# Indirect transfers of a routed feed-forward layer: when landings are looked for, when slots are numbered, a loop written out, and a bias moved from VectorE to ScalarE

## The chip, the core and the metric

The kernel runs on one core of a Trainium2 chip. The metric is the device time of one execution in microseconds. The core has five engines with a queue of instructions each: PE (TensorE, matrix products and transposes into PSUM), DVE (VectorE), ACT (ScalarE), POOL (GpSimd) and SP (SyncE, here only DMA issues and waits). They run side by side and wait for each other through semaphores. An indirect DMA takes the row numbers of its destination from a tile; here POOL issues all of them, 128 rows each.

## The reference

```python
x = x + _L0_conv_ref(_ln_c(x), L0_conv_W, L0_conv_b)   # mixing by channel and by pixel
t = _to_tokens(x)                                       # 16384 tokens of 64 channels
t = t + _L0_ffn_ref(_ln_t(t), gate_w, gate_b, w1, b1, w2, b2)
x = _from_tokens(t, x)

# in _L0_ffn_ref: E = 8 experts, C = 2560 places each
idx = jnp.argmax(probs, axis=-1)
pos = (jnp.cumsum(one_hot, axis=0) * one_hot).sum(-1).astype(jnp.int32) - 1
kept = pos < C
buf = jnp.zeros((E, C, D)).at[idx, pos_safe].set(x, mode='drop')
hmid = jax.nn.relu(jnp.einsum('ecd,edf->ecf', buf, w1) + b1[:, None, :])
ybuf = jnp.einsum('ecf,efd->ecd', hmid, w2) + b2[:, None, :]
y_tok = ybuf[idx, pos_g] * (prb * kept)[:, None]
y = jnp.nan_to_num(y, nan=0.0, posinf=10000.0, neginf=-10000.0)
```

Each token goes to one expert and gets a place there in the order of the tokens. With these inputs the eight experts are chosen by 941, 559, 7729, 1256, 2512, 2424, 646 and 317 tokens.

## The kernel before

**First stage, turns.** The input is taken in 8 groups of 2 images (`NG` = 8), each as 16 columns of 128 tokens. `a_turn` (one function for each of PE, ACT and DVE) normalises and mixes group i and finishes group i-1: turn 0 has no group behind it, turn 8 none in front. `each_turn` writes turns 0 to 2 and 7 and 8 out, and runs 3 to 6 in a loop of two passes of two turns (L347). In a turn DVE does in this order: `normalise`, `root_back`, `choose` (logits, best expert), `number` (a running count), `fill_rows` (the token's row), then `mix_in` (L821 to L834, the mixture) and `place_rows` (L851 to L863, the slot number of each token), then `add_x` and `square_next`. Turns 1 and 2 have `place_rows` ahead of `mix_in`. Turn 8 has no mixture.

**Dispatch.** When DVE has written `slots` (L863) and `rows` of a group, POOL issues 16 indirect DMAs (L463) that write the rows to their slots in `slot_rows` in DRAM. `dispatch` goes through the same `each_turn`, so groups 0, 1, 6 and 7 are straight code and groups 2 to 5 a loop. When all 128 are issued, a marker (L470) lets PE go on, and POOL's sequencer reads how many tokens each expert got (L474). When all have landed, SP loads the slots back, unit by unit.

**Second stage, units.** A unit is four tiles of 128 places of one expert. The list goes through the experts for places 0 to 511, then again for the next 512, and so on; the first unit is cut into two of two tiles, which makes 41 units, 0 to 40. For each, PE turns the tiles, multiplies up (L1113), ACT applies bias and relu (L614), PE multiplies down (L1126), ACT copies to `yT` (L624), PE turns back, DVE adds the second bias (L910), multiplies with the token's probability (L915), replaces values that aren't finite (L922 to L930) and so writes a slot of the ring `ys` (12 slots). PE, ACT and DVE do all 41 units.

**Scatter.** POOL sends a unit with four indirect DMAs (L495, one per tile) from its ring slot to the tokens' rows in `token_out`. For each pair of tiles it compares the expert's count with the pair's first place (`pool.If`, L506) and skips the pair if nobody stands there. With the counts above, 94 transfers are sent; units 16 to 18, 23 to 26, 28, 31 to 34, 36, 39 and 40 send none. Before a unit's comparisons POOL waits until DVE has written it (`y_done`), sent or not. Behind a unit's transfers comes `landed` (L483): it waits until the transfers of the unit `LAG` = 2 back have landed, and only then tells DVE that this ring slot is free (`y_free`). DVE waits for `y_free` of unit n-12 before it writes unit n. The instructions of the sequencer (waits, comparisons, `landed`) run ahead of the transfers, which queue up.

**Tail.** When the slots of all 41 units are free, SP loads `token_out` in 8 parts; PE turns them, DVE adds the first residual, ACT's queue stores.

## Time and profile before

| | |
|---|---|
| three timed runs | 386.69, 386.80, 390.92 us, median 386.8 |
| the profiled execution | 389.54 us, span from first to last instruction 387.7 us |
| mean granted TensorE clock | 0.744 of full speed |
| PE busy | 250.6 us, 65% |
| DVE busy | 251.8 us, 65% |
| POOL busy | 227.3 us, 59%: 128.0 us in the 128 dispatches, 97.2 us in the 94 scatters |
| ACT busy | 144.1 us, 37% |

No engine is busy for more than two thirds of the span, so what decides is which waits end last in each stage. A row of the timeline gives the start, the duration and, in brackets, how long the engine had been idle and what ended that. "issue" means that the profile shows nothing that it waited for. A q behind an engine's name is its sequencer.

### The profile page before, as it was taken

The page shows a single profiled execution, that of the slowest core. Times are in us where ns is not written, and L with a number is a line of the kernel's source. Part 1 is how long each engine was busy: PE and PEld are TensorE (multiplying, and loading weights), DVE is VectorE, ACT ScalarE, POOL GpSimd, SP SyncE. Part 2 cuts the span into 40 slices and gives each one's busy share as a digit, 9 for nine tenths or more (in the row PEclk, how much of TensorE's full clock was granted, in tenths as well). Part 3 has the DMA queues.
Part 4 walks back from the last instruction along what each step waited for, and adds up shares of the span by engine and source line. Part 5 has one row for each costly group of instructions (what it writes and reads, how often), then busy time and mean ns, then how long its engine had stood idle before and what let it go on. Part 6 is the DMA issues. An engine that isn't in the chain of part 4 may idle for free.

```text
span 387.7 us, 5108 instructions
## 1 busy us (share of the span) xinstructions
PE 250.6 (65%) x1516; PEld 181.4 (47%) x1516; DVE 251.8 (65%) x682; ACT 144.1 (37%) x270; POOL 227.3 (59%) x229
## 2 busy tenths in 40 slices
PE   8679676666664976443002899999996798700171
PEld 6566575555664775442000455555553454400160
DVE  4879788696969687837100149999985797950081
ACT  2463524425171615131000357676664465500000
POOL 0101777757777776777675037777777575757200
PEclk9685656666666556656555699999999999965596
DMA  7998020201900000000000688981000000000398
GB/s 201 417 411 323 24 82 23 82 18 43 217 15 14 13 15 12 14 17 13 13 14 16 91 129 134 141 131 40 14 24 29 15 25 19 28 17 22 149 365 361
DMA packets 60250, 36.20 MB, mean 93 GB/s; under 512 B 50187, under 2 KB 52812, under 8 KB 60226
## 3 DMA queue, kind: packets, MB, share of 16 engines
q1 hardware_dynamic: 50786, 25.71, 25.5%
q0 software_dynamic: 7104, 5.87, 5.2%
q10 hardware_dynamic: 2336, 4.33, 2.9%
q8 instruction: 11, 0.18, 0.2%
q14 instruction: 13, 0.11, 0.1%
HBM read 16.23 MB, written 21.20 MB: 97 GB/s over the span
## 4 chain that ended last, share of the span: by engine, by line
POOL 24%; DVE 23%; issue 20%; PE 18%; DMA 7%; ACT 4%; POOLq 2%; SPq 1%; ACTq 0%; DVEq 0%
POOL token_out L495 14%; POOL slot_rows L463 10%; PE psD L1058 5%; DMA x_all<-token_out 3%; DMA token_out<-ys_all,meta_all 2%; DVE squares L711 2%; DVE mix L829 2%; DVE mix L834 2%; PE psM L1012 2%; PE psD L1126 2%; DVE rows L808 2%; DVE x L840 2%; DMA pix<-in_x_dram 1%; PE psX L1113 1%; PE psT L1050 1%
## 5 line engine op out<-in xcount | busy, mean ns | idle before, releaser
L463 POOL DMA_INDIRECT slot_rows<-rows,slots x128 | 128.0, 1000 | 65.7 <-issue 40.1
L495 POOL DMA_INDIRECT token_out<-ys_all,meta_all x94 | 97.2, 1034 | 54.1 <-issue 34.9
L1126 PE MATMUL psD<-hid,w_all 128*64 128x256 f32 (+1 forms) x328 | 44.1, 390 | 9.5 <-DVE with_b L910 7.8
L910 DVE TENSOR_TENSOR with_b<-psD,b_all 128x256 f32<-128x256 f32 (+1 forms) x41 | 17.0, 415 | 50.0 <-PE psD L1136 36.7
L711 DVE TENSOR_REDUCE squares<-sq 128x16 f32<-128x1024 f32 x16 | 19.4, 1215 | 26.7 <-ACT sq L581 26.1
L1058 PE MATMUL psD<-kc,x1T 128*128 128x128 f32 x128 | 28.2, 409 | 7.2 <-ACT x1T L574 6.5
L624 ACT COPY yT<-psD 128x256 f32<-128x256 f32 (+1 forms) x41 | 15.1, 368 | 47.0 <-PE psD L1126 47.0
L1126 PEld LDWEIGHTS psD<-hid,w_all 128*64 128x64 f32 x328 | 20.4, 138 | 24.7 <-ACT hid L614 10.5
L1058 PEld LDWEIGHTS psD<-kc,x1T 128*128 128x128 f32 x128 | 26.1, 311 | 10.0 <-ACT x1T L574 5.1
L614 ACT ACTIVATE hid<-psX,b_cols 128x512 f32<-128x512 f32 (+1 forms) x42 | 26.3, 682 | 1.4 <-PE psX L1113 1.4
L979 PE MATMUL psC<-kc,x_all 128*128 128x128 f32 x112 | 26.0, 426 | 0.0
L614 ACT ACTIVATE hid<-psC,b_cols 128x512 f32<-128x512 f32 (+1 forms) x40 | 25.0, 682 | 0.8 <-PE psC L1113 0.8
L979 PEld LDWEIGHTS psC<-kc,x_all 128*128 128x128 f32 x112 | 24.2, 328 | 0.2 <-issue 0.2
L1113 PE MATMUL psX<-xT,w_all 64*128 64x256 f32 (+1 forms) x168 | 23.9, 404 | 0.4 <-ACT xT L607 0.4
L1050 PE MATMUL psT<-kc,x 128*128 128x128 f32 x32 | 8.0, 400 | 23.9 <-DVE x L840 23.9
L528 ACT ACTIVATE sq<-psC 128x1024 f32<-128x1024 f32 x8 | 8.2, 1024 | 40.0 <-PE psX L986 36.4
L1113 PE MATMUL psC<-xT,w_all 64*128 64x256 f32 (+1 forms) x160 | 22.3, 397 | 0.5 <-ACT xT L607 0.5
L966 PE MATMUL psX<-ident_b 128*128 128x512 bf16 x8 | 3.6, 631 | 28.6 <-POOL pool_mark L470 28.6
L607 ACT COPY xT<-psT 128x256 f32<-128x256 f32 (+1 forms) x21 | 7.9, 377 | 33.9 <-PE psT L1096 33.9
L1012 PEld LDWEIGHTS psM<-cgw,x1T 128*128 128x128 f32 x128 | 18.4, 229 | 4.0 <-issue 4.0
L1171 PE MATMUL psX<-kc,x_in 128*128 128x128 f32 x8 | 2.0, 428 | 27.6 <-DMA x_in<-token_out 27.6
L1113 PEld LDWEIGHTS psX<-xT,w_all 64*128 64x128 f32 x168 | 14.7, 192 | 9.3 <-issue 8.4
(165 smaller groups left out, 510.6 us busy)
## 6 DMA issues: line engine op xcount, KB each, us to landing
slot_rows<-x_all SPq DMA_DIRECT2D x8, 660.0 KB, 8.0
x_all<-slot_rows SPq DMA_DIRECT2D x39, 128.0 KB, 2.8
x_in<-in_x_dram SPq DMA_DIRECT2D x8, 512.0 KB, 4.1
token_out<-zero_row SPq DMA_DIRECT2D x8, 512.0 KB, 10.7
slot_rows<-rows,slots POOLq DMA_INDIRECT x128
x_all<-token_out SPq DMA_DIRECT2D x4, 512.0 KB, 8.5
w_all<-in_L_ffn_w_dram SPq DMA_DIRECT2D x3, 512.0 KB, 9.1
token_out<-ys_all,meta_all POOLq DMA_INDIRECT x94, 2.2
```

What stands on the lines that cost most here:

```text
L463: pool.indirect_dma_start(out=slot_rows, out_offset=bass.IndirectOffsetOnAxis(ap=slots[G.u][:, s:s + 1], axis=0), in_=rows[G.u][:, s, :], ...
L495: pool.indirect_dma_start(out=token_out, out_offset=bass.IndirectOffsetOnAxis(ap=ids[:, i, 1:2], axis=0), in_=ys[b][:, i, :], in_offset=No ...
L614: last = nc.scalar.activation(hid[w][:, half, :, 0:tiles // 2 * P], (psX, psC)[w][:].rearrange("p (a h n) -> p h a n", a=2, h=2)[:, half, ...
L624: nc.scalar.copy(yT[w][:, 0:tiles // 2 * P], psD[:, 512 * w:512 * w + tiles // 2 * P]).then_inc(yT_done, 1)
L711: nc.vector.tensor_reduce(squares[norm][:], (sq1, sq2)[norm][:], AX.X, ALU.add).then_inc(squares_summed[norm], 1)
L910: nc.vector.tensor_tensor(with_b2[:, 0:count, :], psD[:, 512 * w + 2 * P:512 * w + 2 * P + count * C].rearrange("p (i c) -> p i c", c=C), ...
L979: last = nc.tensor.matmul(psC[:, t * P:(t + 1) * P], pixels(G)[:, t, :], centre, start=True, stop=True)
L1012: last = nc.tensor.matmul(p_log[:, t * 2 * E:(t + 1) * 2 * E], x1T[:, t * P:(t + 1) * P], cgw[:], start=True, stop=True)
L1050: last = nc.tensor.transpose((psT, psM)[2 * t // TT][:, t % (TT // 2) * P:(t % (TT // 2) + 1) * P], x1[:, 2 * t:2 * t + 2, :].rearrange("p ...
L1058: last = nc.tensor.matmul(psD[:, t * P:(t + 1) * P], x1T[:, t * P:(t + 1) * P], centre, start=True, stop=True)
L1113: last = nc.tensor.matmul((psX, psC)[w][:, to:to + tiles // 2 * P], w1_all[rows_a, e, half * P:(half + 1) * P], xT[w][rows_a, 0:tiles // 2 ...
L1126: last = nc.tensor.matmul(psD[a * C:(a + 1) * C, 512 * w:512 * w + tiles // 2 * P], w2_all[:, e, half, :], hid[w][:, half, a, 0:tiles // 2 ...
```

## The change

Four edits, joined:

- `LAG` goes from 2 to 6. The wait for `y_done` moves from ahead of the comparisons into `scatter`, so a skipped unit doesn't wait for DVE. Since a slot of a skipped unit can now be called free before PE has turned it, SP loads the second half of the tail, which overwrites such tiles, only when PE has turned the last unit.
- `place_rows` stands ahead of `mix_in` in every turn.
- POOL's dispatch no longer uses the loop: all 8 groups are written out.
- The second bias is loaded as rows beside the first (three times eight rows of 128, b2 twice side by side), turned with it by PE, and added by ACT as the bias column of an activation where the copy to `yT` was. DVE multiplies from PSUM straight into the ring slot. The broadcast load of b2 to all partitions is gone.

```diff
-LAG = 2
+LAG = 6
@@ sync
-            sp.dma_start(b1_rows[:], b1.rearrange("e (h f) -> (e h) f", h=2)).then_inc(weights_in, 16)
+            sp.dma_start(b_rows[0:2 * E, :], b1.rearrange("e (h f) -> (e h) f", h=2)).then_inc(weights_in, 16)
+            for a in range(2):
+                sp.dma_start(b_rows[2 * E:, a * C:(a + 1) * C], b2).then_inc(weights_in, 16)
...
-            sp.dma_start(b2_all[:].rearrange("p e c -> p (e c)"),
-                         b2.rearrange("e c -> (e c)").partition_broadcast(P)).then_inc(b2_in, 16)
...
             sp.wait_ge(y_free, len(UNITS))
-            for b in range(YG):
+            for b in range(YG // 2):
+                load_y(b, b)
+
+            sp.wait_ge(step_mm, slots_turned(len(UNITS) - 1))
+            for b in range(YG // 2, YG):
                 load_y(b, b)
@@ gpsimd
-            each_turn(pool, dispatch)
+            for g in range(NG):
+                dispatch(Turn(0, g + 1))
...
-                pool.wait_ge(y_done, n + 1)
-                start(scattering)
 
                 def scatter(tiles):
+                    pool.wait_ge(y_done, n + 1)
+                    start(scattering)
                     for i in tiles:
@@ scalar
-                nc.scalar.copy(yT[w][:, 0:tiles // 2 * P], psD[:, 512 * w:512 * w + tiles // 2 * P]).then_inc(yT_done, 1)
+                nc.scalar.activation(yT[w][:, 0:tiles // 2 * P], psD[:, 512 * w:512 * w + tiles // 2 * P], ACT.Identity,
+                                     bias=b_cols[:, 2 * E + e:2 * E + e + 1]).then_inc(yT_done, 1)
@@ vector
-                if first:
                     place_rows()
                 if T.front:
                     mix_in()
-                if T.back and not first:
-                    place_rows()
...
-                    with_b2[:, 0:count, :],
+                    ys[b][:, 0:count, :],
                     psD[:, 512 * w + 2 * P:512 * w + 2 * P + count * C].rearrange("p (i c) -> p i c", c=C),
-                    b2_all[:, e:e + 1, :].to_broadcast([P, count, C]), ALU.add).then_inc(y_read, 1)
+                    meta_all[:, e, tiles, 0:1].to_broadcast([P, count, C]), ALU.mult).then_inc(y_read, 1)
                 dve.wait_ge(y_read, n + 1)
-                st.wait(st.done(nc.vector.tensor_tensor(
-                    ys[b][:, 0:count, :], with_b2[:, 0:count, :],
-                    meta_all[:, e, tiles, 0:1].to_broadcast([P, count, C]), ALU.mult)))
```

On DVE, in a turn of the loop, from the end of `fill_rows` to the slots, the order before (`mix` is the mixture, `start` to `slots` are `place_rows`; line numbers are those of the kernel before):

```order
L816 RECIPROCAL rows<-den 128x16
L821 TENSOR_TENSOR sf_all<-psT,kc 128x64
L825 TENSOR_REDUCE sf<-sf_all 128x2x8
...
L829 TENSOR_TENSOR mix<-cf_all,sf 128x1024
...
L834 TENSOR_TENSOR mix<-mix,xn 128x1024
...
L851 TENSOR_TENSOR start<-psM,carry 128x16
...
L858 TENSOR_REDUCE rank<-own 128x2x8
...
L860 SCALAR_TENSOR_TENSOR slot_f<-pick,rank 128x16
```

The same place in the changed kernel, with its own line numbers:

```order
L819 RECIPROCAL rows<-den 128x16
L854 TENSOR_TENSOR start<-psM,carry 128x16
...
L858 TENSOR_TENSOR place<-run,start 128x128
...
L861 TENSOR_REDUCE rank<-own 128x2x8
...
L866 SCALAR_TENSOR_TENSOR slots<-slot_f,over 128x16
L824 TENSOR_TENSOR sf_all<-psT,kc 128x64
L828 TENSOR_REDUCE sf<-sf_all 128x2x8
...
L832 TENSOR_TENSOR mix<-cf_all,sf 128x1024
```

The slot numbers no longer have the two operations on 1024 columns ahead of them. On POOL, the whole dispatch before, up to the marker (`DMA slot_rows` are the transfers, x32 two groups):

```order
L463 DMA slot_rows<-rows,slots 20480x66 x32
L347 UNCONDITIONAL_BRANCH
L347 ISA
L463 DMA slot_rows<-rows,slots 20480x66 x16
L458 REGISTER_ALU
L463 DMA slot_rows<-rows,slots 20480x66 x16
L347 REGISTER_ALU
L347 COMPARE_AND_BRANCH
L463 DMA slot_rows<-rows,slots 20480x66 x32
L470 MEMSET pool_mark 128x1
```

And in the changed kernel:

```order
L441 TENSOR_TENSOR ys_all<-cf_col,kc 64x896
L464 DMA slot_rows<-rows,slots 20480x66 x128
L472 MEMSET pool_mark 128x1
L476 TENSOR_LOAD counts_held
L476 ISA x2
```

The loop's branch is gone, and with it the step from the loop's end to the straight code of groups 6 and 7.

## Rows read from the trace of the kernel before

**Rows 1.** The page's part 4: the chain that ended last, by engine.

```profile
POOL 24%; DVE 23%; issue 20%; PE 18%; DMA 7%; ACT 4%; POOLq 2%; SPq 1%; ACTq 0%; DVEq 0%
```

**Rows 2.** Waits of POOL: us in total, times, longest us.

```profile
POOL slot_rows L463 <- DVE slots L863: 25.4, 3, 20.6
```

**Rows 3.** Timeline of POOL in the dispatch: start us, us, line, [idle before <-what ended it].

```profile
59.21 1.72 POOL L463 DMA_INDIRECT slot_rows<-rows,slots  x1 [0.72 <-issue]
...
83.27 0.98 POOL L463 DMA_INDIRECT slot_rows<-rows,slots  x1 [3.04 <-DVE slots L863]
...
147.57 0.98 POOL L463 DMA_INDIRECT slot_rows<-rows,slots  x1 [1.74 <-DVE slots L863]
...
189.06 0.98 POOL L463 DMA_INDIRECT slot_rows<-rows,slots  x1 [0.30 <-issue]
...
191.74 0.99 POOL L463 DMA_INDIRECT slot_rows<-rows,slots  x1 [1.70 <-issue]
...
209.72 0.98 POOL L463 DMA_INDIRECT slot_rows<-rows,slots  x1 [0.30 <-issue]
```

**Rows 4.** Timeline of DVE: group 1's mixture, then turn 3, last turn 8.

```profile
58.85 1.22 DVE L829 TENSOR_TENSOR mix<-cf_all,sf 128x1024 f32<-128x1024 f32 x1
...
77.49 0.16 DVE L821 TENSOR_TENSOR sf_all<-psT,kc 128x64 f32<-128x64 f32 x1
...
80.62 0.17 DVE L851 TENSOR_TENSOR start<-psM,carry 128x16 f32<-128x16 f32 x1
...
82.26 0.17 DVE L863 SCALAR_TENSOR_TENSOR slots<-slot_f,over 128x16 uint32<-128x16 f32 x1
...
185.45 0.17 DVE L863 SCALAR_TENSOR_TENSOR slots<-slot_f,over 128x16 uint32<-128x16 f32 x1
```

**Rows 5.** Timeline of POOL in the scatters; 52 start from 233.30 to before 306.57.

```profile
233.30 1.11 POOL L495 DMA_INDIRECT token_out<-ys_all,meta_all  x1 [4.19 <-DVE ys_all L930]
...
306.57 0.98 POOL L495 DMA_INDIRECT token_out<-ys_all,meta_all  x1 [2.90 <-issue]
...
327.92 0.99 POOL L495 DMA_INDIRECT token_out<-ys_all,meta_all  x1 [3.19 <-issue]
...
346.95 0.98 POOL L495 DMA_INDIRECT token_out<-ys_all,meta_all  x1 [3.20 <-issue]
...
361.07 0.98 POOL L495 DMA_INDIRECT token_out<-ys_all,meta_all  x1 [0.30 <-issue]
```

**Rows 6.** Chain from 323 to 329 us, two pieces, and the reading of the counts.

```profile
323.75 2.16 DMA token_out<-ys_all,meta_all
...
325.94 0.02 POOLq L483
...
L474 POOLq TENSOR_LOAD <-counts_held x8: 282/287/492, 198.1 to 202.1; - x8
```

**Rows 7.** Second stage: timeline of ACT and DVE, then groups by form (mean ns, idle).

```profile
306.78 0.38 ACT L624 COPY yT<-psD 128x256 f32<-128x256 f32 x1 [0.92 <-PE psD L1126]
...
309.50 0.37 ACT L624 COPY yT<-psD 128x256 f32<-128x256 f32 x1 [0.92 <-PE psD L1126]
...
342.00 0.42 DVE L910 TENSOR_TENSOR with_b<-psD,b_all 128x256 f32<-128x256 f32 x1
...
L910 DVE TENSOR_TENSOR with_b<-psD,b_all 128x256 f32<-128x256 f32 x39 | 16.4, 421 | 13.3 <-POOLq L483 9.2 <-PE psD L1126 4.1
...
L533 ACT ACTIVATE logvar<-squares,eps 128x16 f32<-128x16 f32 x16 | 4.9, 308 | 27.9 <-DVE squares L711 27.9
...
L536 ACT ACTIVATE root<-logvar 128x16 f32<-128x16 f32 x16 | 3.4, 215 | 0.5
```

**Rows 8.** Timeline: DVE's last unit; at the start, tables and an SP issue.

```profile
344.38 0.44 DVE L930 COPY_PREDICATED ys_all<-bad,edge 128x256 f32<-128x256 uint32 x1
...
1.89 1.28 ACT L522 ACT_TABLE_LOAD   x1 [1.89 <-issue]
...
2.91 0.48 SPq L368 DMA_DIRECT2D cw<-in_L_conv_W_dram  x1
```

More of the change, by code:

```diff
@@ L104, in build @@
         ncb = sb("ncb", [C, 1])
-        b2_all = sb("b2_all", [P, E, C])
         w1_all = sb("w1_all", [P, E, F])
         w2_all = sb("w2_all", [P, E, 2, C])
-        b1_rows = sb("b1_rows", [2 * E, P])
-        b1_cols = sb("b1_cols", [P, 2 * E])
+        b_rows = sb("b_rows", [3 * E, P])
+        b_cols = sb("b_cols", [P, 3 * E])
         ident_b = sb("ident_b", [P, P], bf16)
@@ L181, in build @@
         yT = [sb(f"yT{i}", [P, 2 * P]) for i in range(2)]
-        with_b2 = sb("with_b2", [P, UT, C])
         bad = sb("bad", [P, UT, C])
@@ L225, in build @@
         weights_in = sem("weights_in")
-        b2_in = sem("b2_in")
         setup_mm = sem("setup_mm")
@@ L297, in build @@
         N_CONST = 2 * 16
-        N_WEIGHTS = 6 * 16
+        N_WEIGHTS = 8 * 16
         N_SETUP = 4
@@ L595, in _ @@
             nc.scalar.copy(cgw[:], psM[:, 0:2 * E]).then_inc(setup_done, 1)
-            nc.scalar.copy(b1_cols[:], psM[:, 256:256 + 2 * E]).then_inc(setup_done, 1)
+            nc.scalar.copy(b_cols[:], psM[:, 256:256 + 3 * E]).then_inc(setup_done, 1)
             act.wait_ge(z_mm, 1)
@@ L616, in relu @@
                         (psX, psC)[w][:].rearrange("p (a h n) -> p h a n", a=2, h=2)[:, half, :, 0:tiles // 2 * P],
-                        ACT.Relu, bias=b1_cols[:, 2 * e + half:2 * e + half + 1])
+                        ACT.Relu, bias=b_cols[:, 2 * e + half:2 * e + half + 1])
                 last.then_inc(hid_done, 1)
@@ L864, in place_rows @@
                                                    ALU.add).then_inc(slots_done, 1)
-                first = isinstance(i, int) and i in (1, 2)
                 if T.front:
@@ L898, in _ @@
             nc.vector.tensor_copy(counts_held[:], carry[:]).then_inc(counts_ready, 1)
-            dve.wait_ge(b2_in, 16)
             def scaled(n, st):
@@ L934, in _ @@
             for n in range(len(UNITS)):
-                st = Steps(A_STEPS + 3 * n)
+                st = Steps(A_STEPS + 2 * n)
                 scaled(n, st)
@@ L1076, in _ @@
             nc.tensor.matmul(psM[0:C, 128:129], cb[:], ones[0:1, 0:1], start=True, stop=True).then_inc(setup_mm, 1)
-            nc.tensor.transpose(psM[:, 256:256 + 2 * E], b1_rows[:], ident[0:2 * E, 0:2 * E]).then_inc(setup_mm, 1)
+            nc.tensor.transpose(psM[:, 256:256 + 3 * E], b_rows[:], ident[0:3 * E, 0:3 * E]).then_inc(setup_mm, 1)
             pe.wait_ge(pix_step, PIX_STEPS)
```

## The prediction

> **What bounds the kernel now.** I read the chain that ended last first, then the waits, then two timelines. The chain gives GpSimd (POOL) the largest share, 24%, with another 20% of "issue" that lies mostly between its transfers [rows 1]. POOL starts two series of indirect transfers: 128 dispatches (8 groups of 16, the last at 209.72 us) and 94 scatters (the last at 361.07) [rows 3, 5]. So each idle stretch of POOL inside the series is a candidate for the end of the kernel. A regular gap between two of its transfers is 0.30 us.
>
> In the dispatch, POOL waits for slot numbers: 25.4 us in three waits, of which 20.6 is the first group's and can't go [rows 2]. The others end at the start of group 2 (3.04) and of group 5 (1.74); once, after the first transfer of group 7, it stands 1.70 with nothing to wait for [rows 3]. In the scatters there are three stalls inside the series: 2.90, 3.19 and 3.20 us [rows 5]. The chain shows what ends the second: the transfer started at 323.75 takes 2.16 us to land, only then comes POOL's L483 (`landed`), and two more microseconds of sequencer work follow [rows 6]. They stand where the skipped units are (16 to 18, 23 to 26, 31 to 34): with no new transfer to issue, "two units back" is the one just sent. VectorE finishes its last unit at 344.8, 16.2 us ahead of the last scatter [rows 8]: PE, ACT and DVE are not the bound there.
>
> **Dispatch, slots ahead of the mixture.** Numbering a group's slots now comes before `mix_in`, 3.13 us earlier (L821 at 77.49 to L851 at 80.62) [rows 4]. DVE's work stays the same, and `add_x` starts when it did, since both stand ahead of it in either order; no DMA is moved. Group 2 then starts when POOL is through with group 1: 3.04 - 0.30 = 2.74 earlier (its slots would allow 3.13). The groups behind it shift by at least that, at most by 3.13. Group 7 ends this: turn 8 has no mixture, so its slots stay at 185.45; with the 1.01 us from L863 to the transfer (82.26 to 83.27) it can start at 186.46 instead of 189.06, **-2.60** [rows 3, 4].
>
> **Dispatch, written out.** All 128 transfers become straight code. The row that this can touch is the 1.70 us gap at 191.74, 17 transfers behind the end of the loop: **-1.40** if it goes, 0 if it has another cause [rows 3]. I take -1.40: no straight stretch of the scatters, which are written out already, shows such a gap without a landing to wait for. The Trainium skill, Runtime: NRT & Kernel Launch, "Instruction fetch mechanics", says that a taken branch breaks the sequential prefetch of instructions; by that rule the gap goes too, and no row here shows the fetch itself.
>
> **Landings looked for six back.** Each of the three stalls needs the landing of a unit one or two back. Six back, that unit has landed: the third stall would look for the landing of units 25 to 28, of which only 27 was sent, from 327.92 on, 19 us before [rows 5]. A skipped unit costs the sequencer 0.5 us (two branches, a semaphore), now less its wait for y_done; it is hidden if the sequencer is ahead of the transfers, and it is: it reads the counts (L474, behind all 128 dispatches) at 198.1, with 10 transfers still to start, the last at 209.72 [rows 3, 6]. So each stall falls to 0.30: 2.60 + 2.89 + 2.90 = **-8.39** [rows 5].
>
> What it costs: slots of the ring of 12 come free four units later in POOL's program. DVE waited 9.2 us for them before [rows 7]. Unit n may start when POOL has issued unit n-6 (n-10 before). If the sequencer were level with the transfers, unit 28 could start when unit 22 is sent, call it b; unit 35 would be written at b + 7 x 2.81 + 2.40 = b + 22.1 (2.81 and 2.40: the unit's step and DVE's chain after this change, below) and could be sent 0.8 later, as slots are. POOL, with the last scatter of unit 22 and 12 more of 1.36 between, would come for it at b + 14 x 1.36 = b + 19.0: a stall of 3.9. Every transfer that the sequencer is ahead gives back 1.36, so three are enough, and the rows show ten: cost **0**, bound +3.9.
>
> 1.36 is the step of the first 52 scatters, (306.57 - 233.30 - 2.60)/52; with DVE idle it is (361.07 - 346.95)/11 = 1.28 [rows 5]. DVE will now be at work under some ten scatters under which it paused: **+0.3** (I take under half of 10 x 0.075 = 0.75, since DVE also loses an operation).
>
> **Second bias on ScalarE.** DVE loses one operation of 0.42 us of a unit's chain of 2.82 (342.00 to 344.82) [rows 7, 8]; `y_read` still comes from its first one. ACT's copy (L624) becomes an activation with a bias column. Its bounds: 0, and 0.093 us, the difference of L533 (bias column, 0.308) to L536 (none, 0.215) on the same 16 columns; I take 0.09. ACT and PE set the pace together: yT (306.78, right after PE's down product), hid, then the next down product, next yT at 309.50, a ring of 2.72 us, so 0.09 stretches it to 2.81 and the last unit by 41 x 0.09 = 3.7 [rows 7]. That is hidden behind the 16.2 us that DVE is ahead [rows 8], less the scatters' gain of 8.4: 7.8 remain, 4.1 with it. Only the first units count: POOL waits for unit 2 (233.30), gaining 0.42 and losing up to 3 x 0.09: **-0.3**.
>
> Small edits: two more small weight transfers go out on SP ahead of gw and `x_in`, about 0.5 us of issue each [rows 8]: taken as 0, since the first chain runs over x and pix, which go ahead of them; bound +1.0. The 256 KB broadcast of b2 goes from SP's queue ahead of the later loads of x (0). In the tail, the second half of SP's loads waits for PE's last slot transposes, which precede DVE's end at 344.8, so nothing is late.
>
> **Sum:** -2.60 - 1.40 - 8.39 + 0.3 - 0.3 = -12.4. The profiled execution took 389.54 us with a span of 387.7, so the same execution would give 377.1 and a span of 375.3. The three timed runs have a median of 386.8, 2.7 below it (one lies at 390.92); from it, **374.4 us**, 3.2% less. Own range 372.5 to 376.5.
>
> **Rivals.**
> (a) The dispatch gives less, 0.22. In the groups that start right behind their slots the first transfer runs beside the mixture: group 1's took 1.72 us, not 0.98, with `mix` on DVE from 58.85 [rows 3, 4]. If groups 2 to 6 all pay 0.74, POOL reaches group 7 at 189.06 - 2.74 - 1.44 (the wait of group 5) - 0.4 (small ones) + 3.7 = 188.2, and -2.60 becomes -0.9: 376.1; without the 1.40 as well, 377.5. Against it: under most other mixtures POOL's transfers stay at 0.98. The Trainium skill, SBUF — State Buffer, "SBUF: two separate sides", says VectorE and GpSimd share a pair of ports under an exclusive lock, taken also by a DVE operation with two SBUF inputs against a GpSimd operation that reads SBUF. By that rule this rival holds; the trace agrees in group 1 alone.
> (b) DVE starved of ring slots, 0.05: +3.9, 378.3. Against it stands the lead of ten.
> (c) More gain, 0.07: with fewer DVE operations the step of 1.36 falls toward 1.28; half of it over 78 scatters is 3.0: 371.4.
> (d) Slower, 0.02: ScalarE's new activation stretches the ring. It begins to cost above 7.8/36 = 0.22 us per unit (36 units from 3 to 38) and makes the kernel slower than before above (7.8 + 12.4)/36 = 0.56, an activation of 0.93 where the copy took 0.37 [rows 7]. A reload of the function table in each unit would do it: at 1.28 us [rows 8], 41 x 1.28 = 52 us less the cover of 7.8, on 374.4: about 419. The program has no second load, so it gets little.
> (e) The change doesn't do what it says, 0.04: the stalls are not the landing but the skipped units' own sequencer time, since two of the 3.2 us pass after it [rows 6]. Then each stall keeps 2 us: 374.4 + 6 = 380.4. Against it: in steady stretches the sequencer is far ahead.
> The forecast holds the remaining 0.60.
>
> **Range and chances.** 371.5 to 378.5 takes in (a), (b), most of (c). Within 2% (about what a measurement of this kernel can tell from no change) begins above 379.1: (e) and a sum of (a) and (b) lie there. Faster 0.89, same 0.08, slower 0.03.
>
> **What would show it.** Right: group 7 starts near 186.5 and no gap over 0.5 inside it; the last dispatch near 205.7; from the first scatter of unit 2 (near 229.0) to the last (near 348.7) no gap over 0.5; the wait of POOL for slots falls from 25.4 to about 21; DVE waits for L483 but no scatter waits for DVE after unit 2; ACT's yT at 0.46. Wrong: scatter gaps that end with ys_all from DVE (b), first transfers of 1.7 (a), gaps of 2 us with no landing in them (e).

## The result and the profile after

The changed kernel takes 376.99 us (median of 10 runs, 375.6 to 379.2; mean 377.4). Of the ten runs of the kernel before beside it, three fell in a slower state of the chip (394.8 to 395.3 us) and are left out of the comparison; the other seven lie at 386.4 to 386.8 and at 390.4 to 390.9, with a mean of 388.95. The ratio of the means is 0.970, 95% interval 0.966 to 0.975: 3.0% or 11.6 us faster.

The forecast was 374.4 us, a ratio of 0.968 to its base of 386.8. The saving of 12.4 us was thus nearly right, but the time came 2.6 above the forecast: outside its own range of 372.5 to 376.5 and inside the wider one of 371.5 to 378.5, to which the chances belong. The base has a part in this: the kernel before has runs near 386.6 and runs near 390.7, and a median of three falls in one group or the other. Beside the experiments below its medians were 388.2 to 389.5.

The profiled execution took 377.09 us with a span of 375.3, which is exactly the sum's span. That is luck, as the rows show: the dispatch came out 2.9 us short of its two terms, and the start of the units and the scatters made up for it.

The page of the changed kernel: span, busy time, the clock by slices, and the chain by engine.

```profile
span 375.3 us, 5060 instructions
PE 248.4 (66%) x1516; PEld 180.8 (48%) x1516; DVE 231.1 (62%) x641; ACT 147.8 (39%) x270; POOL 228.9 (61%) x229
...
PEclk9676666566666656656555699999999999995577
...
POOL 22%; PE 21%; DVE 21%; issue 14%; ACT 13%; DMA 6%; POOLq 2%; SPq 1%; ACTq 0%; DVEq 0%
...
L464 POOL DMA_INDIRECT slot_rows<-rows,slots x128 | 130.2, 1018 | 62.4 <-issue 38.9
```

"Issue" fell from 20% of the chain to 14% [rows 1], which is some 25 us; the three stalls are 8.4 of them. The rest is not idle time that went: in parts of the second stage the chain now runs over PE and ACT (ACT 13%, before 4%). The last line is new in kind: the 128 dispatches are busy for 130.2 us, where they took 128.0.

POOL's timeline in the dispatch (start, us, [idle before <- what ended it]) answers to [rows 3]:

```profile
80.53 1.84 POOL L464 DMA_INDIRECT slot_rows<-rows,slots  x1 [1.13 <-DVE slots L866]
82.67 0.98 POOL L464 DMA_INDIRECT slot_rows<-rows,slots  x1 [0.30 <-issue]
...
187.89 0.98 POOL L464 DMA_INDIRECT slot_rows<-rows,slots  x1 [0.30 <-issue]
190.61 0.99 POOL L464 DMA_INDIRECT slot_rows<-rows,slots  x1 [1.74 <-issue]
...
208.59 0.98 POOL L464 DMA_INDIRECT slot_rows<-rows,slots  x1 [0.30 <-issue]
```

and DVE beside it:

```profile
79.53 0.18 DVE L866 SCALAR_TENSOR_TENSOR slots<-slot_f,over 128x16 uint32<-128x16 f32 x1
...
80.29 1.23 DVE L832 TENSOR_TENSOR mix<-cf_all,sf 128x1024 f32<-128x1024 f32 x1 [0.16 <-DVE sf L828]
81.55 1.23 DVE L837 TENSOR_TENSOR mix<-mix,xn 128x1024 f32<-128x1024 f32 x1
82.97 1.22 DVE L843 TENSOR_TENSOR x<-mix,psX 128x1024 f32<-128x1024 f32 x1 [0.19 <-DVE mix L837]
...
186.43 0.17 DVE L866 SCALAR_TENSOR_TENSOR slots<-slot_f,over 128x16 uint32<-128x16 f32 x1
```

Group 2 starts 2.74 us earlier (80.53, before 83.27), the number of the forecast, but not for its reason: POOL was not the one that came last, it waited 1.13 us for the slots, which came 2.73 earlier. Group 7 starts at 187.89 instead of 186.46, the gap of 1.7 behind its first transfer still stands, and the last dispatch comes at 208.59, only 1.13 us earlier. Three things are to be seen. Group 7's slots came at 186.43, where the forecast had them stay at 185.45. The transfer at 80.53 takes 1.84: the first mixture operation ends at 81.52, and the transfer 0.85 later. And x1 (L843) now waits 0.19 for the mixture just ahead of it; before, the slots' operations stood between the two.

POOL's timeline of the scatters answers to [rows 5]:

```profile
219.43 0.98 POOL L497 DMA_INDIRECT token_out<-ys_all,meta_all  x1 [9.75 <-DVE ys_all L924]
...
229.98 0.98 POOL L497 DMA_INDIRECT token_out<-ys_all,meta_all  x1 [4.14 <-DVE ys_all L924]
...
348.74 0.98 POOL L497 DMA_INDIRECT token_out<-ys_all,meta_all  x1 [0.30 <-issue]
```

No gap over 0.31 us stands between the second and the third of these rows: all three stalls are gone. From unit 2's first scatter to the last it is 118.76 us (before 127.77). Two waits tell the rest (us in total, times, longest):

```profile
POOL slot_rows L464 <- DVE slots L866: 23.2, 4, 20.6
POOL token_out L497 <- DVE ys_all L924: 18.2, 11, 9.8
```

The stretch from the last dispatch to the first scatter fell from 13.05 us (209.72 to 222.77) to 10.84. In the forecast only the -0.3 of the bias stood for it. The first scatter before:

```profile
222.77 0.98 POOL L495 DMA_INDIRECT token_out<-ys_all,meta_all  x1 [11.96 <-DVE ys_all L930]
```

The windows show what else changed (us, busy time of PE, PEld, DVE, ACT, POOL, then the granted clock as a share of full speed). Before:

```profile
212.00:216.00 4.00, 3.55 (x15) 1.70 (x13) 0.00 (x0) 0.27 (x1) 0.00 (x0) 0.50 0.20 33
216.00:220.00 4.00, 4.00 (x20) 1.59 (x18) 0.00 (x0) 1.37 (x4) 0.00 (x0) 0.51 0.76 103
```

and after:

```profile
212.00:216.00 4.00, 3.55 (x23) 1.56 (x22) 0.00 (x0) 1.11 (x3) 0.00 (x0) 0.77 0.42 61
216.00:220.00 4.00, 3.22 (x32) 2.02 (x30) 1.39 (x7) 2.00 (x6) 0.57 (x1) 1.00 0.86 119
```

Before, the first two units ran with PE at 1.2 GHz up to about 219.9; after, the clock was at 2.4 GHz from 213.8.

So the 12.4 us of span came as: dispatch -1.13, start of the units -2.21, from there to unit 2 +0.01, scatters -9.01, tail -0.1.

### The profile page after: what moved, and what is told of

Its sections match the earlier page's. It is cut to its first block, busy times and chain, and to the rows that moved or that the text cites. A ratio compares the mean times of both kernels' runs of the same rounds, so it can differ in the third digit from the quotient of the medians.

```text
span 375.3 us, 5060 instructions
## 1 busy us (share of the span) xinstructions
PE 248.4 (66%) x1516; PEld 180.8 (48%) x1516; DVE 231.1 (62%) x641; ACT 147.8 (39%) x270; POOL 228.9 (61%) x229
## 4 chain that ended last, share of the span: by engine, by line
POOL 22%; PE 21%; DVE 21%; issue 14%; ACT 13%; DMA 6%; POOLq 2%; SPq 1%; ACTq 0%; DVEq 0%
POOL slot_rows L464 11%; POOL token_out L497 11%; ACT hid L616 6%; PE psD L1120 6%; PE psD L1052 5%; DMA x_all<-token_out 3%; ACT yT L626 3%; DVE squares L714 2%; PE psM L1006 2%; DVE rows L811 2%; DVE mix L832 2%; DVE mix L837 2%; DVE x L843 2%; PE psT L1044 1%; DMA pix<-in_x_dram 1%
## 5 line engine op out<-in xcount | busy, mean ns | idle before, releaser
L464 POOL DMA_INDIRECT slot_rows<-rows,slots x128 | 130.2, 1018 | 62.4 <-issue 38.9
L907 DVE TENSOR_TENSOR ys_all<-psD,meta_all 128x256 f32<-128x256 f32 (+1 forms) x41 | 17.1, 418 | 64.1 <-PE psD L1130 33.1
L714 DVE TENSOR_REDUCE squares<-sq 128x16 f32<-128x1024 f32 x16 | 19.5, 1216 | 27.3 <-ACT sq L583 26.6
L626 ACT ACTIVATE yT<-psD,b_cols 128x256 f32<-128x256 f32 (+1 forms) x41 | 19.3, 470 | 40.6 <-PE psD L1120 40.6
L1044 PE MATMUL psT<-kc,x 128*128 128x128 f32 x32 | 8.9, 432 | 26.1 <-DVE x L843 26.1
L1044 PEld LDWEIGHTS psT<-kc,x 128*128 128x128 f32 x32 | 5.7, 214 | 28.2 <-DVE x L843 28.2
L924 DVE COPY_PREDICATED ys_all<-bad,edge 128x256 f32<-128x256 uint32 (+1 forms) x41 | 18.0, 438 | 1.7
## 6 DMA issues: line engine op xcount, KB each, us to landing
x_all<-slot_rows SPq DMA_DIRECT2D x39, 128.0 KB, 2.8
```

Of the source, the lines that this page charges most:

```text
L464: pool.indirect_dma_start(out=slot_rows, out_offset=bass.IndirectOffsetOnAxis(ap=slots[G.u][:, s:s + 1], axis=0), in_=rows[G.u][:, s, :], ...
L626: nc.scalar.activation(yT[w][:, 0:tiles // 2 * P], psD[:, 512 * w:512 * w + tiles // 2 * P], ACT.Identity, bias=b_cols[:, 2 * E + e:2 * E ...
L714: nc.vector.tensor_reduce(squares[norm][:], (sq1, sq2)[norm][:], AX.X, ALU.add).then_inc(squares_summed[norm], 1)
L924: nc.vector.copy_predicated(ys[n % RING][:, tiles, :].rearrange(flat), bad[:, tiles, :].bitcast(u32).rearrange(flat), edge[:, tiles, :].re ...
L1044: last = nc.tensor.transpose((psT, psM)[2 * t // TT][:, t % (TT // 2) * P:(t % (TT // 2) + 1) * P], x1[:, 2 * t:2 * t + 2, :].rearrange("p ...
```

## The experiments

Landmarks in us, from one profile each: start of group 7, last dispatch, first scatter less last dispatch, last scatter less unit 2's first; then the median, and the ratio of the means to the kernel before on the same chip. The rows come from several chips, on which the kernel before itself has medians of 388.2 to 390.5, so kernels are compared by their ratios. "Before" in the first row is the one beside the changed kernel.

| kernel | group 7 | last disp. | to scatter | scatters | us | ratio (95%) |
|---|---|---|---|---|---|---|
| before | 189.06 | 209.72 | 13.05 | 127.8 | 390.45 | |
| changed | 187.89 | 208.59 | 10.84 | 118.8 | 376.99 | 0.970 (0.966 to 0.975) |
| s1_lag_alone | 188.60 | 209.24 | 13.03 | 120.2 | 381.19 | 0.979 (0.973 to 0.984) |
| s2_slots_alone | 188.01 | 208.70 | 10.88 | 127.6 | 386.77 | 0.996 (0.993 to 0.999) |
| s3_written_alone | 188.81 | 209.45 | 11.57 | 128.6 | 388.18 | 1.000 (0.996 to 1.003) |
| s4_bias_alone | 188.75 | 209.40 | 11.30 | 128.4 | 388.25 | 0.998 (0.993 to 1.002) |
| v1_without_bias | 187.76 | 208.45 | 11.12 | 119.8 | 378.06 | 0.971 (0.967 to 0.976) |
| t1_lag4 | 187.02 | 207.72 | 10.92 | 123.2 | 380.71 | 0.979 (0.972 to 0.985) |
| t2_mix_in_four | 190.44 | 211.13 | 10.48 | 118.8 | 379.19 | 0.975 (0.969 to 0.981) |
| t4_warm_early | 189.51 | 210.15 | 10.80 | 127.4 | 387.84 | 0.999 (0.996 to 1.003) |
| v2_tuned | 186.65 | 207.31 | 12.41 | 119.4 | 379.36 | 0.973 (0.968 to 0.979) |
| w1_order_only | 185.40 | 206.06 | 10.78 | 118.7 | 376.16 | 0.970 (0.966 to 0.974) |

**Each edit alone (s1 to s4).** The kernel before with one edit of the four.

> The kernel before with only the landing edit (LAG 6, the wait for y_done inside each pair of transfers, the second half of the last loads waiting for PE). Theory (the three stalls are landings of the transfer just sent): all three stalls of 2.9 to 3.2 us in the series of scatters fall to 0.3, the stretch from unit 2's first scatter to the last one falls from 127.8 us to about 119 (118.8 in the changed kernel), the time falls by 8 to 9 us, 2.1 to 2.3%. Rival (the skipped units' own sequencer time): gaps of about 2 us stay and the time falls by 2 to 3 us. Rival (DVE now starves for slots of the ring): gaps that end with ys_all appear, and the gain is 4 to 5 us.

All three stalls went and nothing starved; the scatters shrank by 7.6 us and the time by 2.1%. The landing theory holds at its lower end: 0.8 us less than the 8.4 of the three stalls, since the steps between the transfers grew a little (40 of the 94 took over 1.0 us; 37 before).

> The kernel before with only the slots numbered ahead of the mixture. Theory (POOL's indirect transfer that begins beside the first mixture operation on DVE stands still until that operation ends, and then needs 0.84 us more): the first transfers of groups 2 to 6 take 1.2 to 1.9 us instead of 0.98, the start of group 7 comes at 187.5 to 188.3 instead of 189.06, and the time falls by 0.8 to 1.5 us (0.2 to 0.4%). My forecast of before (no such stand-still beyond group 1): group 7 starts at 186.5, 2.6 us less. Rival (it only looked so because TensorE's granted clock was lower in turn 3 in that execution): first transfers stay at 0.98 and group 7 starts where its own slots allow.

First transfers of groups 2 to 6 took 1.39 to 1.84 us, and group 7 started at 188.01: the theory of the stand-still, and not the forecast. But that isn't all of it. Group 7's own slots came at 186.55, 1.1 us later than before; with the 1.01 us from slots to transfer [rows 3, 4] they alone would have allowed 187.56, and the stand-still accounts for the 0.45 behind that. The time fell by 0.4%.

> The kernel before with only the dispatch written out. If the gap of 1.70 us behind the first transfer of group 7 came from the loop, it goes and the last dispatch comes 1.4 us earlier. If it comes with the count of the transfers or with the place (both kernels have it behind the 113th), it stays at 1.7 and the time is that of before within 0.3 us. I expect the second.

As expected by the second: 1.70 us at the same transfer, now in straight code, and a ratio of 1.000.

```profile
188.81 0.98 POOL L463 DMA_INDIRECT slot_rows<-rows,slots  x1 [0.31 <-issue]
191.48 0.98 POOL L463 DMA_INDIRECT slot_rows<-rows,slots  x1 [1.70 <-issue]
```

> The kernel before with only the second bias added by ScalarE (and its two small loads). Theory: POOL is the bound of the scatters, DVE is ahead, so from unit 2's first scatter to the last one nothing changes but the steps: 127.8 us by less than 1.0, the three stalls stay, the time falls by 0 to 1 us. Rival (fewer DVE operations collide with the transfers): the mean step falls from 1.36 to 1.32 and the time by 3 us. Rival (ACT and PE's ring, longer by 0.09 us per unit, becomes the bound): slower by 1 to 4 us.

The interval of the ratio is -2.6 to +0.8 us, so it leaves the expected gain of 0 to 1 us open; the rivals, 3 us faster and 1 to 4 us slower, are out. The stalls stayed; one was longer (4.26 where before 2.90), as was one in s3 (4.54), so their length varies by over 1 us from one execution to the next. The single effects add up to 2.8% (2.14 + 0.38 + 0.05 + 0.22), the joined change gives 3.0%.

**The bias edit beside the landings (v1).** The three other edits joined.

> The kernel before with three of the four edits: landings six back, slots ahead of the mixture, dispatch written out; the second bias stays on VectorE. Theory (with the landings gone the scatters run without a pause, so each VectorE operation less is a collision less with a transfer): from unit 2's first scatter to the last 120.0 to 120.4 us, as with the landing edit alone (120.19), against 118.75 in the changed kernel; the dispatch as in the changed kernel; the time 1.2 to 1.6 us above the changed kernel's. Rival (the bias edit is worth nothing, as the forecast has it): 118.8 and the same time.

119.8 us of scatters: in the series the edit is worth 1.0 us, for which the forecast had nothing. 39 of the scatters took over 1.0 us here, 34 with the bias on ACT. One profile each would be thin, but all seven profiles with six back, the bias on ACT and no early start of PE have 118.2 to 119.0, the two with the bias on DVE 119.8 and 120.2. At the start of the units, where the forecast had its 0.3, the edit also shows, as the table under t4 has it. The times don't tell the two kernels apart: the ratios are 0.971 and 0.970, with intervals that overlap.

**How far back (t1).** `LAG = 6` becomes `LAG = 4` in the changed kernel.

> The changed kernel with landings looked for four units back instead of six. Theory (a skipped unit's look waits for the landing of the last transfer sent when it is fewer than the number of skipped units plus one back): behind units 16 to 18 (three skipped) no stall, since unit 18 looks for unit 14; behind 23 to 26 and 31 to 34 (four skipped each) the last one looks for units 22 and 30, the ones just sent, so two stalls of 2.5 to 3.2 us come back, and the time is 4.5 to 6 us above the changed kernel's. Rival (the skipped units' own sequencer time was the cause and six back only gave it a lead): no stall or three equal ones.

Exactly the two stalls with four skipped units came back, 2.84 and 2.14 us, and none at the one with three:

```profile
320.81 0.98 POOL L497 DMA_INDIRECT token_out<-ys_all,meta_all  x1 [2.84 <-DVE ys_all L924]
...
335.18 0.98 POOL L497 DMA_INDIRECT token_out<-ys_all,meta_all  x1 [0.30 <-issue]
338.29 0.98 POOL L497 DMA_INDIRECT token_out<-ys_all,meta_all  x1 [2.14 <-DMA token_out<-ys_all,meta_all]
```

The chain there has the transfer of 335.18 landing for 2.16 us, then L485. The scatters are 4.5 us longer than in the changed kernel, and by the ratios (0.979 and 0.970) the time some 3 us, less than the 4.5 to 6 expected. This settles rival (e): the look itself was the cause, not the skipped units' own sequencer time.

**What the first transfers wait for (t2).**

```diff
-                    st.wait(st.done(nc.vector.tensor_tensor(
-                        thc(mix[:]), cf_all[...].to_broadcast([P, TT, 2, C]), thc(over_c(sf[:])), ALU.add)))
+                    for q in range(4):
+                        qt = slice(q * TT // 4, (q + 1) * TT // 4)
+                        piece = nc.vector.tensor_tensor(
+                            thc(mix[:])[:, qt], cf_all[...].to_broadcast([P, TT // 4, 2, C]),
+                            thc(over_c(sf[:]))[:, qt], ALU.add)
+                    st.wait(st.done(piece))
```

> The changed kernel with the first mixture operation (L832, 1.23 us, both inputs in SBUF) cut into four operations of a quarter each. Theory (a transfer of POOL that begins beside such an operation stands until that operation ends, then takes 0.84 us more): the first transfers of groups 0 to 6, now 1.17 to 1.84 us, take at most 1.2 us, POOL's group 7 starts about 2 to 3 us earlier if its slots allow, but its slots come 0.2 to 0.3 us later per turn since three operations more stand on DVE's chain; the time falls by 0 to 1 us. Rival (the stand-still is not of one operation but of DVE being at work at all): first transfers stay at 1.2 to 1.9.

The first transfers fell to 0.98 to 1.29. But now the second one begins inside the next operation of the mixture, L841, that was left whole, and waits for its end. POOL and, below it, DVE, in group 1:

```profile
61.05 0.98 POOL L464 DMA_INDIRECT slot_rows<-rows,slots  x1 [1.14 <-DVE slots L870]
62.33 1.95 POOL L464 DMA_INDIRECT slot_rows<-rows,slots  x1 [0.30 <-issue]
```

```profile
60.69 1.48 DVE L834 TENSOR_TENSOR mix<-cf_all,sf 128x256 f32<-128x256 f32 x4
62.21 1.23 DVE L841 TENSOR_TENSOR mix<-mix,xn 128x1024 f32<-128x1024 f32 x1
```

62.21 + 1.23 + 0.84 = 64.28, and the transfer ends at 62.33 + 1.95 = 64.28. So the collision is with one operation, not with a busy DVE; and taking it away at one place moved it to the next. Each turn of DVE takes about 0.2 us more. The profiled execution is 2.3 us longer than the changed kernel's; the intervals of the two ratios overlap, so the times alone don't show it slower.

**The start of the units (t4).** The kernel before with TensorE kept busy ahead of the last dispatch. In the kernel that ran, the 50 matmuls stand in place of the 8, not ahead of them as the expectation has it.

```diff
+            pool.sem_inc(queued, 1)
             nc.gpsimd.memset(pool_mark[:], 0.0).then_inc(all_sent, 1)
...
+            pe.wait_ge(queued, 1)
+            keep_busy(psX, 50)
             pe.wait_ge(all_sent, 1)
-            keep_busy(psX, 8)
```

> The kernel before, with TensorE kept busy by 50 matmuls from the moment on at which POOL's sequencer has queued all dispatches (about 198 us), ahead of the 8 it has anyway. Before, the granted clock stayed at 1.2 GHz from 209.4 to 219.5, through the first units' work; in the changed kernel it rose at 213.6. Theory (the 2.2 us that the changed kernel gained between the last dispatch and the first scatter came from the clock): with the clock at 2.4 GHz ahead of 214 the stretch from the last dispatch to the first scatter falls from 13.05 us to 10.5 to 10.9, and the time by about 2.2 us. Rival (it came from the ScalarE bias or the loads): the stretch stays at 13.

In the profiled execution the clock was up from 203.7 on and the stretch 10.80 us, as expected. The time wasn't: 0.999 (0.996 to 1.003). The other profiles suggest why: the stretch follows the moment at which the clock rises, and that differs from one execution of much the same kernel to another. All fourteen profiles without an early start of PE, by the time from the last dispatch to the rise, with the stretch in us:

| rise after | bias on ACT | bias on DVE |
|---|---|---|
| 4.0 to 4.7 | t2 10.48, t3 10.48, w1 10.78 | s2 10.88 |
| 5.0 to 5.6 | changed 10.84, t1 10.92 | v1 11.12 |
| 6.4 | s4 11.30 | s3 11.57 |
| 10.1 to 10.4 | x1 12.66, v3 12.78, x2 12.79 | before 13.05, s1 13.03 |

Down a column is the clock, across a row the bias edit. So of the 2.2 us about 1.9 are the clock's and not the change's: x1, v3 and x2 below, which have all four edits, didn't get them. The 0.3 of the forecast's bias term are in the rest. Nine of the fourteen rise early. If the kernel before does so as often, which one profile of it can't show, an earlier start gives less than 1 us on average, and that is inside the interval of t4.

**Two changes of order and an earlier start (v2, w1).** In the changed kernel, `sf` is computed ahead of `place_rows` (so the first mixture operation follows the slots at once), and the addition to `carry` goes between the second mixture operation and x1. v2 has the early start of t4 as well.

```diff
                     fill_rows()
+                if T.front:
+                    factor()
+                if T.back:
                     place_rows()
...
-                    st.wait(st.done(nc.vector.tensor_tensor(mix[:], mix[:], xn[:], ALU.mult)))
+                    last = st.done(nc.vector.tensor_tensor(mix[:], mix[:], xn[:], ALU.mult))
+                    if T.back:
+                        count_on()
+                    st.wait(last)
```

> The changed kernel with three small edits: the two operations for sf stand ahead of the slots, so that the first mixture operation begins right behind the slots and ends 0.35 us sooner after them; the addition to carry stands between the second mixture operation and x1 and covers x1's wait of 0.19 us; TensorE is kept busy with 50 matmuls from the moment at which POOL's sequencer has queued all dispatches, in place of the 8 behind the last dispatch. Theory (a transfer waits for the end of a mixture operation; VectorE's turn was 0.08 us longer; the granted clock sets the start of the units): first transfers of groups 2 to 6 take 0.98 to 1.5 us in place of 1.38 to 1.84, group 7 starts at 186.6 to 187.3 in place of 187.89, the stretch from last dispatch to first scatter is 10.5 to 10.9, and the time falls by 0.7 to 1.5 us against the changed kernel. Rival (the slots 0.35 us later cost what the shorter stand-still gives): group 7 starts at 187.6 to 188.2 and the time stays.

> The changed kernel with the two changes of order alone: the operations for sf ahead of the slots, the addition to carry between the second mixture operation and x1; TensorE's start as in the changed kernel. Theory (the early start of TensorE was what cost the kernel with all three its time: its granted clock rose at 201.6, fell back at 211.8 and stayed at 1.2 GHz up to 228.9, through the first units): group 7 starts at 186.5 to 186.8 and the last dispatch comes at 207.2 to 207.5 again, the stretch to the first scatter is back at 10.4 to 11.6 us (13.05 at worst, if the clock rises as late as in the kernel before), and the time is 0.5 to 1.5 us below the changed kernel's 377.0. Rival (the changes of order cost the time elsewhere, since VectorE's turn changed): the stretch from last dispatch to unit 2's first scatter stays above 25 us and the time at 379.

In both, the first transfers of groups 0 to 6 fell to 1.12 to 1.21 us, and the last dispatch comes at 207.31 and 206.06. But in v2 unit 2's first scatter came 27.5 us behind the last dispatch, 21.3 in w1 and 21.4 in the changed kernel: the clock rose at 201.6 and fell again, and stayed at 1.2 GHz over 17 us of the units' work:

```profile
205.00:210.00 5.00, 4.53 (x21) 1.86 (x19) 0.00 (x0) 0.00 (x0) 2.79 (x4) 1.00 0.06 14
...
220.00:224.00 4.00, 4.00 (x19) 2.18 (x15) 0.00 (x0) 0.37 (x1) 1.68 (x2) 0.50 0.90 138
```

Its six times lie at 377.0 to 377.6 (three) and 381.1 to 382.5 (three). The mean granted clock is 0.770 in the first three and 0.754 to 0.758 in the others. Without the early start, w1's profiled execution took 374.2 us (span 372.4), but its ratio is 0.970, that of the changed kernel, so the times don't show it faster. In its profile the slots of group 7 come at 183.85 and group 7 starts at 185.40, 2.6 and 2.5 us earlier than in the changed kernel's; half of that (1.25 us) is turn 3, in which that execution of the changed kernel lost time. Turn 3 here:

```profile
79.39 1.21 POOL L464 DMA_INDIRECT slot_rows<-rows,slots  x1 [0.48 <-issue]
```

```profile
78.39 0.18 DVE L874 SCALAR_TENSOR_TENSOR slots<-slot_f,over 128x16 uint32<-128x16 f32 x1
78.52 1.22 DVE L833 TENSOR_TENSOR mix<-cf_all,sf 128x1024 f32<-128x1024 f32 x1
79.78 1.22 DVE L838 TENSOR_TENSOR mix<-mix,xn 128x1024 f32<-128x1024 f32 x1
80.92 0.15 DVE L844 TENSOR_TENSOR carry<-carry,psM 128x8 f32<-128x8 f32 x1
```

**The gap that stayed (t3, v3, x1, x2).** The gap stands ahead of the 114th transfer in all twelve profiles with 128 dispatches, 1.70 to 1.75 us. Four kernels, executed once each (376.2, 374.8, 377.6 and 377.6 us), left out the last transfers of a group: `for s in range(S - 4 if G.g == 1 else S)` (t3, and x1 again), `S - 1` in group 1 (x2), `S - 4` in group 7 (v3).

> The changed kernel without the last four transfers of group 1 (the rows of 512 tokens are not dispatched), with the waits for them lowered by as much. It asks what the 1.7 us gap behind transfer 113 (the first of group 7) hangs on. If on the count of POOL's transfers: it stands behind transfer 113 again, which is now the fifth of group 7, so that four transfers of 1.28 stand between the start of group 7 and the gap. If on the place in the program or on DVE's work around it: it stays behind the first transfer of group 7. I expect the count.

> The changed kernel without the last four transfers of group 7 (the rows of 512 tokens are not dispatched). With four fewer in group 1 the gap of 1.7 us was gone altogether, neither at the 113th transfer nor behind the first of group 7. If it hangs on what came ahead (the number of transfers issued and where the group stands in it), it is here as in the changed kernel, behind transfer 113. If it hangs on the whole number of transfers or on chance, it is gone here too.

> The changed kernel without the last four transfers of group 1 (rows of 512 tokens not dispatched), once more. Twelve of thirteen profiles show 1.70 to 1.75 us of idle time at exactly the 114th transfer; the one kernel without it is this one. If it is this kernel's doing, the gap is absent again; if it was chance, it stands at the 114th transfer, the sixth of group 7.

> The changed kernel without the last transfer of group 1 (rows of 128 tokens not dispatched). If the idle time hangs on the count of transfers alone, it stands at the 114th, now the third of group 7. If on the place in group 7, it stays ahead of its second transfer, now the 113th. If it is absent, as with four fewer, then dropping transfers ahead of it takes it away whatever the number, and neither count nor place alone is the cause.

In t3 and in x1 no idle time over 0.31 stands at any transfer of group 7, where the count, which I expected, would have kept the gap; in v3 it is 1.75 behind group 7's first, as in the changed kernel; in x2 it stands again ahead of the 114th, which is there the third of group 7, and is shorter:

```profile
187.31 0.98 POOL L464 DMA_INDIRECT slot_rows<-rows,slots  x1 [0.31 <-issue]
188.59 0.98 POOL L464 DMA_INDIRECT slot_rows<-rows,slots  x1 [0.30 <-issue]
190.47 0.98 POOL L464 DMA_INDIRECT slot_rows<-rows,slots  x1 [0.90 <-issue]
```

So it isn't chance and not the loop. The count goes with where it stands, and how far into group 7 the 114th transfer comes goes with how long it is: 1.74 as the second, 0.90 as the third, nothing as the sixth; those are three points and no mechanism. A fetch of instructions in flight isn't it either: the DMA records in the changed kernel's trace have no packet that loads instructions between 175.4 and 203.2 us. What POOL waits for there the profile doesn't say, and it stays open.

## Where the prediction was wrong, and where it was right

The time missed the forecast's own range. The landings, two thirds of the forecast, came as forecast; both terms of the dispatch failed, -4.0 forecast and -1.13 measured.

- **What bounds the kernel** was read rightly for the two series of POOL: DVE lost 20.7 us of work (251.8 to 231.1), and the end of the scatters moved with POOL's stalls and transfers alone. The tail behind the last scatter is the same 26.6 us. The stretch between the series, in which PE's clock counts, was left out.
- **Landings, -8.39 and +0.3.** Right: -9.01 with the bias edit, -8.0 without it (v1), -7.6 alone (s1). The bound of +3.9 for the ring wasn't touched: no scatter behind unit 2 waited for DVE over 0.31 us. t1 shows the rule behind it: the distance must exceed the skipped units in a row.
- **Second bias, -0.3.** Right where it was put: at a like rise of the clock the first scatter comes 0.2 to 0.4 us earlier with the edit (the table under t4), and ACT's operation takes 0.475 us, forecast 0.46. What was left out is rival (c)'s mechanism, at a third of its size: one DVE operation less is fewer transfers that begin beside one, -1.0 us over the series (v1).
- **Slots ahead of the mixture, -2.60: the step that failed.** Group 7 started at 187.89, 1.43 us behind the forecast's 186.46. Two premises of the term were wrong. The first: "DVE's work stays the same, and `add_x` starts when it did", so that group 7's slots stay at 185.45. They came at 186.43, which with the 1.01 from slots to transfer allows 187.44 at the earliest: 0.98 of the 1.43. The second: POOL goes through groups 2 to 7 at the pace of before. The first transfers of the groups stood still beside the mixture, and POOL came 0.45 later than the slots allowed, the rest. In all nine profiles of kernels with the slots ahead of the mixture and of `sf`, group 7 starts 1.45 to 1.47 behind its slots.
- **Rival (a)** had the stand-still right, and its sign came (first transfers up to 1.84). It gave 188.2 for group 7 and, without the 1.40, 377.5 us. That both are near the measured 187.89 and 376.99 is in part luck: it too had the slots at 185.45 and POOL alone as the bound, while POOL in fact waited for slots at groups 2 and 5, 0.83 us each beyond the regular 0.30. Up to group 7 POOL's busy time rose by 2.2 us, and the waits at the groups' starts fell by 3.4 (5.1 to 1.7). The forecast took "under most other mixtures POOL's transfers stay at 0.98" as evidence against (a), and saw the stand-still in group 1 alone. Its trace has three of them: 1.76 us at 37.50, 1.72 at 59.21, and this one inside group 2:

```profile
100.01 1.32 POOL L463 DMA_INDIRECT slot_rows<-rows,slots  x1 [0.30 <-issue]
```

The other transfers beside a mixture began ahead of its operation or in the last 0.11 us of it. What counts is what DVE runs, and for how long still, at the transfer's start.

- **The gap, -1.40: failed.** It was put down to the loop since no straight stretch of the scatters showed one. The scatters are only 94; the row of the gap said nothing of loops. By the rule of the Trainium skill, Runtime: NRT & Kernel Launch, "Instruction fetch mechanics", that a taken branch breaks the sequential prefetch, the gap would have gone with the loop; s3 kept it in straight code, 1.70 us.
- **Not in the sum: the clock, about -1.9.** The clock of PE at 212 to 220 stood in the trace of before at 0.50, and a profile of one execution was taken as typical. The two failed terms (+2.9) cancel with the clock (-1.9) and the scatters' surplus over their terms (-0.9): this is the luck in the exact span.
- **The price of the move on DVE itself.** This is the first premise. x1 now waits 0.19 us for the mixture in the turns of the loop, and x1 falls back by 0.07 to 0.21 us in each turn from turn 4 on, 0.5 in all. The other 0.5 is of these two executions: x1 was 0.84 ahead of before in turn 2 and 0.54 behind in turn 3, where the mean granted clock from 59 to 78 us was 0.53 (before 0.68). Over all profiles, group 7's slots come at 184.99 to 185.90 with the old order (five profiles, mean 185.3) and at 185.55 to 187.83 with the new one (eight, t2 aside, mean 186.6).

## What to carry to other kernels

A look for a landing n steps back is a wait for the newest transfer as soon as n steps in a row send nothing: set the distance by the longest run of skipped steps, not by the latency. A new order of the same operations is not free for the engine that runs them: what now follows its input at once may wait for it. When work is moved ahead so that two engines start together, check what the slower starter now begins beside, and quote the row of a transfer that begins there, not of one that merely overlaps. Before taking a gap as a property of the code around it, ask what else is the same at that place in other kernels: here the count of the transfers.

## What the runs showed of the hardware

- A transfer of POOL (0.98 us) that begins while DVE runs an operation with both inputs in SBUF ends 0.84 us after that operation. Put as max(0.98, end of the operation + 0.84 - start), for L832, L837, L804, L919 and L924 where they began ahead of the transfer, this gives 201 of the changed kernel's 222 transfers within 0.04 us (0.98 for all would give 175), and with the operations of that kind in the kernel before (its L915 among them) 206 of 222; the others are off by at most 0.17. An operation that reads one input from PSUM (L843, L907) makes no transfer wait: 13 transfers began inside one, and each took 0.98. Examples: 80.53 to 82.37 beside L832 (to 81.52), and in the scatters 1.23 us for each that begins 0.05 behind a copy_predicated. The Trainium skill, SBUF — State Buffer, "SBUF: two separate sides", has this lock; by that rule the transfer would be blocked up to the operation's end, and the trace agrees. It also says that the one who holds the pair holds it for the whole instruction; here DVE's L837 began at 81.55, 0.03 us after L832, with the transfer under way, and took its usual 1.23.
- The same 50 matmuls ahead of the units brought the clock up in one execution (t4: 0.50 to 1.00 at 203.7, still 1.00 at 220; PE was busy for 1.1 of the 4 us from 212 on) and let it fall in another (v2: 1.00 up to 211.8, then 0.50 up to 228.9; PE was busy for 2.0 of the 4 us from 210 on, and for all of 220 to 224). What decides between them stays open. v2's two sets of times lie 4 us apart.
- POOL's indirect transfers stand still once, ahead of the 114th, by up to 1.75 us: in thirteen profiles by 1.70 to 1.75, in one (x2) by 0.90, in two (t3, x1) not at all. What it waits for is open.
